# Macaron network on one core: splitting the next layer's attention weights in the stage before, no barrier between layers, tables scaled in four pieces

### What is the reference?

```
x = x + 0.5 * ffn(layernorm(x))        # ffn: DEPTH = 2 layers, the same weights both times
x = x + attn(layernorm(x))             # causal attention over 2048 tokens, 16 heads
x = x + 0.5 * ffn(layernorm(x))

def _layer(x, wqkv, qs, ksc, wo, lg, lb, w1, b1, w2, b2):   # x: 2 x 2048 x 256, float32
    h = shift_token(x)
    q, k, v = split(h @ wqkv, 3)                 # 8 heads of 64
    q, k = l2norm(q) * qs, l2norm(k) * ksc
    q, k = rotary_xpos(q, k)                     # tables of cos, sin and scale by position
    o = local_attention(q, k, v)                 # windows of 128, one window back
    x = x + o @ wo
    h = layernorm(shift_token(x)) * lg + lb
    a, g = split(h @ w1 + b1, 2)
    return x + (a * gelu(g)) @ w2 + b2
```

### What was edited?

The splits of the projection weights go into a function `prepare`, called by ScalarE and VectorE at the end of the MLP or, for the first layer of a half, of the normalisation. The two layers of a half are written out instead of looped, and the barrier between them is gone; single waits stand in its place. The rotary table is scaled in four pieces (2, 4, 5 and 5 of 16 windows) before the first and after the first three steps. The output weights are split after step 0, and TensorE waits for them at step 4. One duplicate block of constants is dropped.

```
 ScalarE
+            def prepare(p):
+                nc.scalar.preload_act_table(ACT.Exp)
+                act.wait_ge(attn_w, (p + 1) * 16 * 9)
+                for c in range(3):
+                    cols = slice(c * INNER, (c + 1) * INNER)
+                    nc.scalar.activation(wq_hi[:, :, cols], wqkv_sb[:, :, cols], ACT.Copy).then_inc(wq_high, 1)
+                    if c == 0 and p % DEPTH:
+                        nc.scalar.activation(hT_hi[:, 0], shifted(XA, 0), ACT.Copy).then_inc(h_high, 1)
...
-                act.wait_ge(attn_w, p * 16 * 9 + 16 * 9)
-                for c in range(3):
-                    cols = slice(c * INNER, (c + 1) * INNER)
-                    nc.scalar.activation(wq_hi[:, :, cols], wqkv_sb[:, :, cols], ACT.Copy).then_inc(wq_high, 1)
-                    if c == 0:
-                        stage(0, 0)
-                nc.scalar.activation(wo_hi, wo_sb, ACT.Copy).then_inc(wo_high, 1)
-                act.wait_ge(wq_low, p * 3 + 3)
+                if p % DEPTH == 0:
+                    stage(0, 0)
...
                 for s in range(4):
                     step(s, s, True, s >= 1, s >= 2, s)
+                    if s == 0:
+                        nc.scalar.activation(wo_hi, wo_sb, ACT.Copy).then_inc(wo_high, 1)
+                        act.wait_ge(wq_low, p * 3 + 3)
...
                 block(NB - 1, False, False)
+                if p % DEPTH + 1 < DEPTH:
+                    prepare(p + 1)

             def layers(n, half):
-                with act.Fori(0, DEPTH) as l:
+                for l in range(DEPTH):
                     p = l + DEPTH * half
-                    nc.scalar.preload_act_table(ACT.Exp)
                     layer(p)
-                    act.drain().then_inc(mlp_end, 1)
-                    act.wait_ge(mlp_end, FREE + p * 4 + 4)
...
 VectorE, in norm's step
+                    if isinstance(j, int) and j == NB + 1 and q != 1:
+                        prepare(q)
...
+            def prepare(p):
+                for c in range(3):
+                    cols = slice(c * INNER, (c + 1) * INNER)
+                    dve.wait_ge(wq_high, p * 3 + (c + 1))
+                    tt(wq_lo[:, :, cols], wqkv_sb[:, :, cols], wq_hi[:, :, cols].bitcast(F32), ALU.subtract).then_inc(wq_low, 1)
...
-                dve.wait_ge(attn_w, p * 16 * 9 + 16 * 9)
-                for c in range(3):
-                    cols = slice(c * INNER, (c + 1) * INNER)
-                    dve.wait_ge(wq_high, p * 3 + (c + 1))
-                    tt(wq_lo[:, :, cols], wqkv_sb[:, :, cols], wq_hi[:, :, cols].bitcast(F32), ALU.subtract).then_inc(wq_low, 1)
-                tt(tab.rearrange("p (w n) -> p w n", w=WPB), tab.rearrange("p (w n) -> p w n", w=WPB),
-                   gains.rearrange("p s d -> p (s d)").unsqueeze(1).to_broadcast([P, WPB, 4 * LD]), ALU.mult).then_inc(tab_ready, 1)
-                dve.wait_ge(tab_ready, p + 1)
+                TABS = (0, 2, 6, 11, WPB)
+                def scale_tables(i):
+                    a, b = TABS[i], TABS[i + 1]
+                    tt(tab4[:, a:b, :], tab4[:, a:b, :], gains.rearrange("p s d -> p (s d)").unsqueeze(1).to_broadcast([P, b - a, 4 * LD]),
+                       ALU.mult).then_inc(tab_ready, 1)
+                dve.wait_ge(attn_w, (p + 1) * 16 * 9)
+                if p % DEPTH:
+                    dve.wait_ge(m_hn_lo, p * NB)
+                scale_tables(0)
                 for s in range(4):
+                    dve.wait_ge(tab_ready, p * 4 + max(s, 1))
                     step(s, s, True, s >= 1, s >= 2, s)
+                    if s < 3:
+                        scale_tables(s + 1)
...
 VectorE, MLP block
                     low(n, NC - 1)
                     if ahead:
                         hn_low(n + 1)
+                    elif p % DEPTH + 1 < DEPTH:
+                        prepare(p + 1)
                     add(n)
...
 TensorE, step
+                    if t0 == 1:
+                        pe.wait_ge(kv_zero, p * 2 + 2)
+                        if p:
+                            pe.wait_ge(y_added, p * 2 * NB)
...
+                    if t0 == 4:
+                        pe.wait_ge(wo_low, p + 1)
...
-                pe.wait_ge(attn_w, p * 16 * 9 + 16 * 9)
-                pe.wait_ge(kv_zero, p * 2 + 2)
-                pe.wait_ge(wo_low, p + 1)
                 for s in range(4):
                     step(s, s, True, s >= 1, s >= 2, s)
-                with pe.Fori(1, NT // 4) as q4:
+                for s in range(4, 8):
+                    step(s, s % 4, True, True, True, s)
+                with pe.Fori(2, NT // 4) as q4:
...
 GpSimd
+                stage(0, 0)
+                if p % DEPTH:
+                    wait_alone(pool, w2_ready, p * 2 * NB)
                 nc.gpsimd.memset(KT[:, 1, :, :], 0.0).then_inc(kv_zero, 1)
                 nc.gpsimd.memset(V[:, 3, :], 0.0).then_inc(kv_zero, 1)
-                stage(0, 0)
-                wait_alone(pool, wo_high, p + 1)
-                gt(wo_lo, wo_sb, wo_hi.bitcast(F32), ALU.subtract).then_inc(wo_low, 1)
                 for s in range(4):
                     step(s, s, True, s >= 1, s >= 2, s)
+                    if s == 0:
+                        wait_alone(pool, wo_high, p + 1)
+                        gt(wo_lo, wo_sb, wo_hi.bitcast(F32), ALU.subtract).then_inc(wo_low, 1)
```

More of the change, by code:

```diff
@@ L86, in shape_constants @@
         picks[KS + 3 * h:KS + 3 * h + 3, h] = 1.0
[L87 to L93, removed]
+    return np.concatenate([ident, mean, causal_k, before, causal_q, before, causal_q, none, picks], 1).astype(np.float32)
+C_ID, C_MEAN, C_CK, C_ODD, C_EVEN, C_FIRST, C_PICK = (k * P for k in (0, 1, 2, 3, 4, 6, 8))
+C_CQ = C_EVEN
+NCONST = 9 * P
 def macaron(nc, x, W_dq, W_uq, W_dkv, W_uk, W_uv, W_o, wqkv, q_scale, k_scale, wo, ln_g, ln_b, w1, b1, w2, b2,
@@ L107, in macaron @@
         maskb = ctx.enter_context(nc.sbuf_tensor("maskb", [P, 3, P], BF16))
-        SPACE = 35300
+        SPACE = 35428
         SHARED_BY_LAYER = 11300
@@ L277, in macaron @@
         mlp_w = sem("mlp_w")
-        mlp_end = sem("mlp_end")
         tab_ready = sem("tab_ready")
@@ L380, in macaron @@
         FREE = 1
-        START_FREE = [x_turned, x_kept_act, x_kept_dve, y_kept_act, y_kept_dve, y_turned, mlp_end, l_out, c_kept]
+        START_FREE = [x_turned, x_kept_act, x_kept_dve, y_kept_act, y_kept_dve, y_turned, l_out, c_kept]
         START_FREE_DMA = y_out + [mt_in]
@@ L636, in load @@
                 sp.wait_ge(x_kept_dve, FREE + NB)
-                sp.wait_ge(setup, 3)
+                sp.wait_ge(setup, 4)
                 sp.dma_start(resid, XB[:, :, :]).then_inc(resid_moved, 16)
@@ L688, in layers @@
                         attn_weights(l + 1)
-                        sp.wait_ge(mlp_end, FREE + p * 4 + 4)
+                        sp.wait_ge(y_added, (p + 1) * 2 * NB)
                         mlp_weights(l + 1)
@@ L1016, in layers @@
             def layers(n, half):
-                with pe.Fori(0, DEPTH) as l:
+                for l in range(DEPTH):
                     p = l + DEPTH * half
                     layer(p)
-                    pe.drain().then_inc(mlp_end, 1)
-                    pe.wait_ge(mlp_end, FREE + p * 4 + 4)
             def causal(n):
@@ L1221, in norm @@
                 skewed(act, step)
+                if q != 1:
+                    prepare(q)
[7 more added lines that the diff above has]
+                        nc.scalar.activation(hT_hi[:, 0], shifted(XA, 0), ACT.Copy).then_inc(h_high, 1)
             def layer(p):
@@ L1451, in load @@
                 cp(maskb[:, 0, :], ident).then_inc(setup, 1)
-                cp(maskb[:, 1:3, :], const[:, C_CQ:C_CQ + 2 * P].rearrange("p (a n) -> p a n", a=2)).then_inc(setup, 1)
+                cp(maskb[:, 1, :], const[:, C_CQ:C_CQ + P]).then_inc(setup, 1)
+                cp(maskb[:, 2, :], const[:, C_CK:C_CK + P]).then_inc(setup, 1)
                 with dve.Fori(0, NB // 2) as h:
@@ L1577, in step @@
                         x_add(s - 4 - r % 2, r % 2)
-                dve.wait_ge(attn_w, p * 16 * 9 + 16 * 9)
-                for c in range(3):
-                    cols = slice(c * INNER, (c + 1) * INNER)
-                    dve.wait_ge(wq_high, p * 3 + (c + 1))
-                    tt(wq_lo[:, :, cols], wqkv_sb[:, :, cols], wq_hi[:, :, cols].bitcast(F32), ALU.subtract).then_inc(wq_low, 1)
-                tt(tab.rearrange("p (w n) -> p w n", w=WPB), tab.rearrange("p (w n) -> p w n", w=WPB),
-                   gains.rearrange("p s d -> p (s d)").unsqueeze(1).to_broadcast([P, WPB, 4 * LD]), ALU.mult).then_inc(tab_ready, 1)
-                dve.wait_ge(tab_ready, p + 1)
+                TABS = (0, 2, 6, 11, WPB)
[7 more added lines that the diff above has]
+                scale_tables(0)
                 for s in range(4):
+                    dve.wait_ge(tab_ready, p * 4 + max(s, 1))
                     step(s, s, True, s >= 1, s >= 2, s)
+                    if s < 3:
```

(10 more changed lines are left out.)

### Where does the old version spend its time?

One profiled execution on the slowest core, in us unless ns is written; L12 is line 12 of the kernel. 1 busy time (PEld: TensorE's weight loads), 2 busy tenths in 40 slices (PEclk: granted clock), 3 DMA queues, 4 the chain that ended last, 5 costly groups with the idle time before them and its releaser, 6 DMA issues. The chain is left out here.

```text
span 4051.1 us, 81552 instructions
## 1 busy us (share of the span) xinstructions
PE 3745.6 (92%) x25936; PEld 2688.8 (66%) x25936; DVE 2753.7 (68%) x6336; ACT 2471.8 (61%) x4833; POOL 1516.0 (37%) x1334
## 2 busy tenths in 40 slices
PE   5999999899989779999999999979999998999897
PEld 4888878688878543444444444337888786888785
DVE  3888855788865537777777777438888556888654
ACT  2777744577754223666666666646777545777542
POOL 1666611566631122112111111116666114666311
PEclk8999999999999887999999999999999999999998
DMA  4000010000000100000000000020000100000002
GB/s 146 1 0 0 0 51 0 16 0 0 0 8 0 45 2 3 2 4 4 3 3 4 4 2 4 2 99 1 0 0 0 51 0 15 1 0 0 8 0 83
DMA packets 43295, 56.98 MB, mean 14 GB/s; under 512 B 19824, under 2 KB 35008, under 8 KB 42304
## 3 DMA queue, kind: packets, MB, share of 16 engines
q1 hardware_dynamic: 43072, 54.16, 4.0%
HBM read 39.98 MB, written 12.59 MB: 13 GB/s over the span
## 5 line engine op out<-in xcount | busy, mean ns | idle before, releaser
L1717 DVE TENSOR_REDUCE arena<-banks 128x1 f32<-128x512 f32 (+3 forms) x1280 | 719.0, 607 | 308.8 <-PE banks L1084 156.4
L1408 ACT ACTIVATE arena<-banks 128x1024 f32<-128x1024 f32 (+3 forms) x640 | 553.8, 894 | 280.5 <-PE banks L1132 147.6
L1281 ACT ACTIVATE local_space<-local_space 128x256 f32<-128x256 f32 x1024 | 601.3, 589 | 185.7 <-DVE local_space L1565 185.7
L1084 PE MATMUL banks<-arena 96*128 96x512 bf16 (+3 forms) x1280 | 425.6, 366 | 39.6 <-ACT arena L1394 18.7
L1084 PEld LDWEIGHTS banks<-arena 96*128 96x128 bf16 x1280 | 116.3, 98 | 364.9 <-DVE arena L1717 195.1
L815 PE MATMUL banks<-wq_hi,ht_hi 128*128 128x512 f32 x768 | 304.8, 397 | 56.0 <-POOL wo_lo L1829 46.3
L1132 PE MATMUL banks<-arena 108*128 108x512 bf16 (+3 forms) x1280 | 352.2, 349 | 1.6 <-ACT arena L1408 1.2
L1813 POOL TENSOR_TENSOR local_space<-local_space,half_neg 128x8 f32<-128x8 f32 x128 | 210.8, 1647 | 347.6 <-DVE local_space L1575 281.7
L1560 DVE CUSTOM_DVE_ANT_0 local_space<-banks,const 128x256 f32<-128x256 f32 x800 | 291.3, 420 | 45.5 <-PE banks L877 45.0
L1809 POOL TENSOR_TENSOR local_space<-local_space 128x1024 f32<-128x1024 f32 x128 | 304.5, 2379 | 5.6 <-DVE local_space L1508 4.9
L1624 DVE SCALAR_TENSOR_TENSOR local_space<-banks,layer_space,local_space 128x512 f32<-128x512 f32 (+1 forms) x192 | 143.9, 749 | 238.7 <-PE banks L955 157.9
(11 more groups left out here) (172 smaller groups left out, 8554.2 us busy)
## 6 DMA issues: line engine op xcount, KB each, us to landing
resid<-XB SPq DMA_DIRECT2D x2, 4098.0 KB, 12.3
layer_space<-in_tables SPq DMA_DIRECT2D x4, 2048.0 KB, 15.6
layer_space<-in_L_ffn_wqkv SPq DMA_DIRECT2D x4, 1536.0 KB, 11.3
XB<-resid SPq DMA_DIRECT2D x12, 512.0 KB, 7.4
layer_space<-in_L_ffn_w SPq DMA_DIRECT2D x8, 640.0 KB
arena<-in_L_attn_x SPq DMA_DIRECT2D x8, 512.0 KB, 4.9
out<-arena SPq DMA_DIRECT2D x8, 512.0 KB, 3.0
XB<-resid SPq DMA_DIRECT2D x4, 513.0 KB, 5.8
```

The costliest lines, as they stand in the source:

```text
L1084: last = mm(bank[:, 0:w], QT[own][0:KS, h, (4 * qb + r) * P:(4 * qb + r + 1) * P], KTc[own][0:KS, h, kc * BLK:kc * BLK + w], start=True, s ...
L1281: nc.scalar.activation(S[:, h, :], S[:, h, :], ACT.Exp, bias=NMX[:, h:h + 1], scale=RN[:, rn, h:h + 1], accum_out=SUM[:, h:h + 1]).then_in ...
L1408: nc.scalar.activation(PR[:, t % 2, 2 * hp:2 * hp + 2, 0:w], banks[:, 2 * hp:2 * hp + 2, 0:w], ACT.Exp, scale=CSCALE).then_inc(e_done, 1)
L1717: nc.vector.reduce_max(MXP[qb % 2][:, r * HG + h, kc:kc + 1], banks[:, bank_of(kind, it), 0:w], AX.X).then_inc(s1_max, 1)
```

### What were the times without the change?

| what | value |
| --- | --- |
| runs | median 4050.35 us (4046.88 to 4053.12, n = 3) |
| profiled execution | time 4052.88 us, span 4051.1 us, mean granted TensorE clock 0.967 |
| PE (TensorE) busy | 3745.6 us, 92% |
| DVE (VectorE) busy | 2753.7 us, 68% |
| ACT (ScalarE) busy | 2471.8 us, 61% |
| POOL (GpSimd) busy | 1516.0 us, 37% |

### Did it help?

Run time went down by 0.99%.

| kernel | median, us | runs | profiled execution, us | span, us | granted clock |
| --- | --- | --- | --- | --- | --- |
| before | 4048.61 (4046.86 to 4053.12) | 4 | 4052.88 | 4051.1 | 0.967 |
| after | 4009.73 (4008.36 to 4012.37) | 4 | 4008.36 | 4006.5 | 0.973 |

The ratio is 0.9901, with a 95% interval of 0.9886 to 0.9916: 38.9 us less, by the interval 34 to 46.

A forecast was written before the change was run, and what follows sets the result against it. TensorE, over 90% busy, was held by idle gaps opening the four local-attention layers. Two boundaries at 10.5 us (21 us) plus two normalisations at 2 us (4 us) gave 25 us less, 4025 us, range 4006 to 4040.

The forecast's parts named there:

- the sum, 25 us: Whole kernel: 21 us from the two layer boundaries plus 4 us from the two normalisations, giving 4025 us.
- the fill of the pipeline: First steps of each local-attention layer: later scaling pieces and the output split on GpSimd give back 4 us per start.
- the first rotation come 14.6 us sooner: At each of two layer boundaries: VectorE's first rotation begins near 728.6 instead of 743.2 us, 14.6 us gained.
- a row of the second step: Second step's VectorE profile: rotation follows the reductions with no gap, cited for scaling pieces (about 5.7 us) landing between first steps.
- 10.5: Net gain in us at each layer boundary: 14.6 less 4 given back, counted twice as 21 us.
- 6.56 us for the whole table: Layer start before the change: VectorE cannot rotate until its 6.56 us table scaling ends at 743.1 us.
- 5.7: Scaling pieces after the first, about 5.7 us, land on VectorE between the layer's first steps.
- VectorE's splits delay the last multiply by 2 us: At the normalisations: splits of 4.0 us, ready from 83.8 us, stand ahead of VectorE's last multiply, delaying it 2 us.
- 2 us be left: Net gain at each of two normalisations: first rotation about 6 us sooner, less 4 us given back.
- The danger that was named: All four starts' fill absorbs scaling pieces and output split, and unrolled layers cost instruction-loading stalls: about 4060 us.
- The hope in the other direction: Every step: waits whose values no longer come from a layer register could shorten it, to near 4005 us.

### Why was the prediction right?

The forecast was 4025 us with a range of 4006 to 4040, and faster with a chance of 0.88; the kernel took 4009.73 us against 4048.61. Direction, mechanism and range held; the sum, 25 us against 38.9, was too small. The term that was mis-sized most is what the fill of the pipeline (a layer's first steps) gives back: 4 us at each of the four starts were predicted, 16 us together, and 9.3 us were measured.

**The main cause.** TensorE hardly stands any more at the start of the four local-attention layers. Ahead of the first projection it stood 12.9 us at each boundary between layers, now not at all; behind a normalisation it stood 10.25 us, now 2.9 and 3.4 us. With the waits of the next steps, its idle time ahead of the projections' first product fell from 56.0 to 16.1 us, that is by 39.9 us. The four starts, each measured from a point late in the stage before (a late addition of the MLP, or the normalisation's third multiply) to the layer's fourth step, became 35.3 us shorter together, while the other 28 attention steps stayed at 353.0 to 353.6 us in each layer. No single edit carries it: four things stood one behind the other between the stages, and undoing any one in the changed kernel gives 9 to 13 us of the starts back. With the barrier between layers put back, the starts are 8.6 us longer (kernel 4024.34 us); with the projection weights split at the layer's start, 9.7 us (4027.46); with the table scaled in one piece, 11.1 us (4028.82); with the output weights split first, 13.1 us (4024.64). The four add up to 42 us, more than the whole, so some of them hide each other; barrier and splits don't, for undone together they cost 18.6 us (4027.24).

**The layer boundaries: right in the first rotation, short in the fill.** The prediction let TensorE go straight on and the first rotation come 14.6 us sooner; it came 15.0 us sooner at both boundaries, and TensorE's 12.9 us gap is gone. It then gave back 4 us for the scaling pieces and the output split in the first steps, from a row of the second step in which a rotation follows VectorE's reductions with no gap. Measured at the fourth step, 2.0 and 1.2 us went back, so each boundary brought 13.0 and 13.8 us, not 10.5. The row holds for the second step, where the 1.22 us piece did land in full: the second rotation lost 1.5 and 0.7 us of the gain. It does not hold for the next two steps, and there the sum went wrong. In the second layer of the kernel before, VectorE stands between reductions and rotation of the third step for ScalarE's exponentials, 1.59 us, and 1.49 us in the fourth:

```profile
760.49 0.17 DVE L1575 TENSOR_SCALAR local_space<-local_space 128x8 f32<-128x8 f32 x1
762.25 0.20 DVE L1522 RECIPROCAL local_space<-local_space 128x8 f32<-128x8 f32 x1 [1.59 <-ACT local_space L1281]
```

In the changed kernel the piece of 1.49 us stands in that wait:

```profile
742.40 1.49 DVE L1603 TENSOR_TENSOR layer_space<-layer_space 128x1280 f32<-128x1280 f32 x1
744.24 0.20 DVE L1542 RECIPROCAL local_space<-local_space 128x8 f32<-128x8 f32 x1 [0.36 <-ACT local_space L1289]
```

The two pieces there, 3.0 us of work, made the way from the second rotation to the fourth 0.5 us longer at each boundary.

**The scaling was priced too high.** The prediction took 6.56 us for the whole table. In the changed kernel with the table in one piece, where it runs alone, the same instruction takes 4.41 us; the rest was GpSimd's split of the output weights running at the same time. The change took this collision of 2 us apart as well. About 1.2 us of it reached the old first rotation (an estimate: TensorE's sixth product, which the rotation needs, ended at 741.98 us, and it began at 743.26). The pieces carry 4.2 us, not 5.7, behind the first step.

**The normalisations.** The prediction had VectorE's splits delay the last multiply by 2 us, TensorE start near 91 us, the first rotation come 6 us sooner and 2 us be left. At the first, the multiply started 1.4 us later, TensorE at 89.92 instead of 95.98 us, the first rotation came 8.9 us sooner measured from the third multiply, and 5.6 us were left at the fourth step. At the second, 5.7 and 2.8 us. About 3 us went back at each, so here the 4 us were near. The first gained more in part by the luck of the clock: in the profile before TensorE ended that normalisation at half clock (its last 16 statistics matmuls took 3.2 us there and 1.9 us in the profile after).

**The danger that was named did not come.** Written-out layers were feared for instruction-loading stalls, up to 4060 us. Alone in the kernel before they took 4044.34 us against 4048.23: ScalarE, which in the loop left the barrier 2.8 us behind GpSimd, left it together with GpSimd. The Trainium skill, "Runtime: NRT & Kernel Launch", section on instruction fetch mechanics, says that a taken branch to code that is not in the window holds execution until that code is fetched; the 2.8 us that went with the loop would fit, and the stall itself shows only as time in which ScalarE waited for nothing that the profile names. The waits whose values came from a register went with the loop too, and no run separates the two. The hope in the other direction, that waits with constant values would shorten every step, to near 4005 us, fell, though the measured time lies closer to it than to 4025: 28 steps take 353.0 to 353.3 us before, 353.2 to 353.4 with only the layers written out, and 353.5 to 353.6 after.

**What is left.** By the starts 35.3 of 38.9 us are explained. The median time less the starts is 3745 to 3754 us in the eight kernels, in no order of theirs. The stretches that make the 9 us are those from attention to MLP (64.2 to 69.7 us), from a join to the normalisation (33.2 to 35.8) and from the end of the second normalisation through the causal attention to the third (1245.5 to 1252.4). Their length goes with the clock: of the 32 stretches from attention to MLP, those under 64.5 us had 3 to 7 us at a granted clock of 0.50, the longest, 69.7 us, had 20.5 us. Outside the starts TensorE spent 217 us at 0.50 before and 187 us after, and that part of the profiled execution was 9.2 us shorter; inside the starts it was 55 and 27 us. Whether the change itself moves the clock outside the starts stays open, and so does whether barrier and splits help each other beyond their sum: the medians say so (barrier 14.6 us with the splits ahead, none with them late), the starts don't (8.6 and 8.9).

### What carries over to other kernels?

At a stage's start, list everything that TensorE's first product and the first consumer wait for, in order, and move each piece into the stage before or behind the first steps; here undoing any one of four cost 9 to 13 us. None of the four was tried alone in the kernel before; the written-out layers were, and gave 3.9 us. A busy share of 92% hides such gaps: the idle time ahead of one group of matmuls, 56.0 us, was the row that told it. Work put into a pipeline's fill is to be priced step by step, by the waits that the engine has in each, not by one row with no gap: here the second step had no room, and the third and fourth had 1.5 us each.

### What did the runs show of the hardware?

- VectorE's scaling of the table, both inputs in SBUF, waits for GpSimd's split of the output weights: the whole table took 6.55 to 6.56 us beside the split and 4.41 to 4.43 us alone at each of the four starts, and a 0.68 us piece started 0.1 us behind the split took 2.78 us. The wait shows as a longer instruction and not as idle time. It goes the other way as well: GpSimd's power took 1.74 to 1.79 us beside VectorE's splits and 1.01 us otherwise. The Trainium skill, "SBUF — State Buffer", section on the two sides of SBUF, says that the two engines share a port pair that one of them holds for a whole instruction; the traces agree for the split, since 2.78 us is the 2.23 us that it still ran and 0.55 us more, near the piece's own time. Not every pair collides: a piece of 1.22 us began at 730.22 us beside GpSimd's 1.65 us power of the second step (from 729.60 us) and took no longer than its size makes it (1.21 us by the 0.68 and 4.41 us of the smallest and the largest, an estimate).
- A short stand of TensorE can cost clock later: after 2.67 us of idle time with the barrier put back, it ran 1 us at full clock and then 2.9 us at 0.50, matmuls of 0.63 instead of 0.39 us. After 2.07 us of idle time without the barrier the clock stayed at 1.00. The length alone does not decide: in the first layer of the changed kernel a stand of 2.00 us (to 98.85 us), soon after the clock had risen, was followed at once by matmuls at half clock, and one of 2.00 us in the second layer (to 727.34 us) was not. The Trainium skill, "TensorE: Matmul & The Clock Gate", in its part on the clock gate, says that the clock has two levels and follows TensorE's activity; the rows show the two levels, and that with the barrier back the fall came about 1 us after the gap had ended.
- The loop over two layers cost ScalarE 2.8 us at a layer boundary, more than its 1.28 us table load: written out, ScalarE started together with GpSimd. Whether the jump back or the waits with values from a register cost it is not shown.
